# A graph-attention layer: turned K rows one by one behind groups of products, a new order on VectorE, and marker weights in unused columns of Q

**Profile.** One profiled execution on the slowest core, in us unless ns is written; L12 is line 12 of the kernel. 1 busy time (PEld: TensorE's weight loads), 2 busy tenths in 40 slices (PEclk: granted clock), 3 DMA queues, 4 the chain that ended last, 5 costly groups with the idle time before them and its releaser, 6 DMA issues.

```text
span 762.9 us, 13991 instructions
## 1 busy us (share of the span) xinstructions
PE 699.3 (92%) x4608; PEld 449.4 (59%) x4646; DVE 553.6 (73%) x1305; ACT 396.8 (52%) x940; POOL 403.9 (53%) x399
## 2 busy tenths in 40 slices
PE   0999599898999999998999999999999999999992
PEld 0544244744444655443767676666777787787870
DVE  4549849495423234235988898899999999999997
ACT  0320220122131212302898988998989987676760
POOL 1007778777777777777777777777810010010011
PEclk9999699998999999999999999999999999999997
DMA  7789796879737398600635454445373434252203
GB/s 239 168 283 359 283 333 215 299 248 349 255 129 255 130 307 294 244 4 4 225 127 213 142 198 156 184 127 210 112 264 117 146 133 158 102 185 102 97 2 135
DMA packets 69638, 143.67 MB, mean 188 GB/s; under 512 B 22187, under 2 KB 54251, under 8 KB 65599
## 3 DMA queue, kind: packets, MB, share of 16 engines
q1 hardware_dynamic: 47084, 119.42, 43.8%
q10 hardware_dynamic: 9136, 17.39, 7.0%
q0 software_dynamic: 13344, 5.92, 3.8%
HBM read 77.99 MB, written 64.80 MB: 187 GB/s over the span
## 4 chain that ended last, share of the span: by engine, by line
PE 73%; DVE 7%; SPq 6%; issue 5%; DMA 5%; ACT 1%; another core or an unknown queue 0%; ACTq 0%; DVEq 0%; POOLq 0%
PE bank L1023 17%; PE bank L1221 12%; PE bank L1261 11%; PE bank L1242 10%; PE bank L1017 9%; SPq L490 5%; PE bank L1285 4%; DMA V<-in_edge_attr_dram 3%; PE bank L1233 2%; DVE AR L1687 2%; PE bank L1130 2%; PE bank L1267 2%; PE bank L1081 1%; PE bank L1226 1%; DMA kv_rows<-AR 1%
## 5 line engine op out<-in xcount | busy, mean ns | idle before, releaser
L591 POOL DMA_INDIRECT w_tab<-pay,idx x330 | 342.9, 1039 | 154.0 <-issue 99.9
L852 ACT ACTIVATE AR<-AR,nmx 128x512 f32<-128x512 f32 (+1 forms) x180 | 118.5, 661 | 22.6 <-DVE nmx L1696 22.4
L1687 DVE CUSTOM_DVE_ANT_0 AR<-bank,AR,MX 128x512 f32<-128x512 f32 (+1 forms) x120 | 115.2, 987 | 9.0 <-remote 7.7
L1221 PE MATMUL bank<-KT,QT 64*128 64x512 f32 (+1 forms) x480 | 105.5, 540 | 6.1 <-ACT bank L860 2.7
L1017 PE MATMUL bank<-AR 128*128 128x512 f32 (+1 forms) x288 | 108.6, 537 | 2.1 <-issue 1.8
L1023 PE MATMUL bank<-AR 128*128 128x512 f32 x240 | 107.5, 603 | 2.5 <-ACT AR L780 2.5
L1261 PE MATMUL bank<-AR,V 128*64 128x128 f32 x1520 | 103.9, 276 | 0.0
L868 ACT ACTIVATE AR<-bank 128x512 f32<-128x512 f32 (+1 forms) x150 | 81.1, 562 | 22.7 <-PE bank L1242 22.2
L1261 PEld LDWEIGHTS bank<-AR,V 128*64 128x64 f32 x1520 | 86.7, 137 | 10.2 <-issue 10.1
L666 POOL DMA_INDIRECT AR<-kv_rows,xd x10 | 10.6, 1060 | 147.2 <-PE bank L1261 126.0
L1017 PEld LDWEIGHTS bank<-AR 128*128 128x128 f32 x288 | 56.0, 197 | 50.1 <-issue 46.7
(11 more groups left out here) (270 smaller groups left out, 958.6 us busy)
## 6 DMA issues: line engine op xcount, KB each, us to landing
w_tab<-ztile SPq DMA_DIRECT2D x20, 2280.0 KB, 14.3
AR<-w_tab SPq DMA_DIRECT2D x20, 2048.0 KB
AR<-w_tab SPq DMA_DIRECT2D x10, 1344.0 KB
w_tab<-ztile SPq DMA_DIRECT2D x3, 1800.0 KB
w_tab<-pay,idx POOLq DMA_INDIRECT x330
w_tab<-ztile SPq DMA_DIRECT2D x2, 1700.0 KB, 8.9
kv_rows<-AR ACTq DMA_DIRECT2D x9, 256.0 KB
kv_rows<-V ACTq DMA_DIRECT2D x9, 256.0 KB
```

What stands on the lines that cost most here:

```text
L591: pool.indirect_dma_start(out=w_tab, out_offset=bass.IndirectOffsetOnAxis(ap=idx[:, k, j:j + 1], axis=0), in_=pay[:, k % RING, j, :], in_o ...
L852: act.activation(ws[g][u % 4][hh][:, 0:n], ws[g][u % 4][hh][:, 0:n], ACT.Exp, bias=nmx[:, u % 4, hh:hh + 1], accum_out=DG[g][:, c, 2 * p + ...
L1221: last = mm(bs[hh][:, 0:m], qs[hh], KT[64 * hh:64 * hh + 64, p, d0:d0 + m], start=not over[hh], stop=over[hh] and g < 2, skip_group_check= ...
L1687: v.tensor_tensor_reduce(out=ws[g][u % 4][hh][:, 0:n], in0=use(("s", u, hh))[:, 0:n], in1=Wt[w % 2][:, 0:n, h], scale=1.0, scalar=MX[g - 1 ...
```

**Starting point.**

- median of 3: 767.35 us (766.72 to 768.77)
- profiled execution, its own time: 764.78 us
- its span: 762.9 us
- granted TensorE clock, mean: 0.978
- TensorE matmul busy: 699.3 us (92%)
- VectorE busy: 553.6 us (73%)
- ScalarE busy: 396.8 us (52%)
- GpSimd busy: 403.9 us (53%)
- chain that ended last: PE 73%, DVE 7%, SPq 6%

**Reference program.**

```python
x_norm = layernorm(x, ln_g, ln_b)                     # 1250 nodes x 512
q, k, v = (x_norm @ W + b for W, b in ((Wq, bq), (Wk, bk), (Wv, bv)))   # 8 heads of 64
ws = einsum('ehd,ehd->eh', q[origin], k[destination]) * SCALE * edge_weights   # 41250 edges
att = segment_softmax(ws, origin)
values = segment_sum(att[:, :, None] * v[destination], origin)
gnn = x + (values @ W1 + b1) @ W2 + b2
mq, mk = elu(x @ mWq + mbq) + 1, elu(x @ mWk + mbk) + 1   # the "mix", linear attention
mix = (mq @ (mk.T @ mv) / (mq @ mk.sum(0))) @ mWp + mbp
x = x + gnn + mix                                     # then a shifter on some columns
```

**Patch.** The K rows are turned one by one, each behind a group of products named in `K_BEHIND`: rows 0 and 1 behind groups of Q of the second piece, 2 and 3 behind K, 4 and 5 behind V of it, 6 to 8 in the third piece, and row 9 behind a group of the mix's Q. ScalarE's copies follow the same table, and the order of the transposing banks (`TAU`) with them. TensorE waits ahead of the mix only for the copies of the turned inputs, not for all K rows. VectorE interleaves its searches and copies otherwise. The weights for `marker_check` are loaded directly behind the edges, ahead of the first emptying, into columns 512 to 1216 of `QT`, in place of the memory of `V`; ScalarE's first write of these columns waits for the check. VectorE's wait for the stored K rows goes behind the first piece of the mix's Q.

```diff
-TAU = [("x", 0, k) for k in range(KC)]
-for _j, (_t0, _n) in enumerate(PIECES):
-    if _j < 2:
-        TAU += [("x", _j + 1, k) for k in range(KC)]
-    TAU += [("k", _t0 + i) for i in range(_n)]
+K_BEHIND = {("q", 1, 1): 0, ("q", 1, 3): 1, ("k", 1, 1): 2, ("k", 1, 3): 3, ("v", 5): 4, ("v", 7): 5,
+            ("q", 2, 3): 6, ("k", 2, 3): 7, ("v", 9): 8, ("mq", 0, 1): 9}
+TAU = [("x", 0, k) for k in range(KC)] + [("x", 1, k) for k in range(KC)] + [("k", 0), ("k", 1)]
+TAU += [("x", 2, k) for k in range(KC)] + [("k", t) for t in range(2, NT)]
...
-        wchk = V[0:QL, 0:6, :].rearrange("p t d -> p (t d)")[:, 0:330 * H].rearrange("p (t h) -> p t h", h=H)
+        wchk = QT[0:QL, :, 4 * P:4 * P + 704]
...
             sp.dma_start(sWk, wv(Wk)).then_inc(s_w4[1], 16)
             load_edges()
+            rows = w_edge.rearrange("(p t) h -> p (t h)", p=QL)
+            sp.dma_start(wchk[:, 0:3, :], rows[:, 0:3 * 704].rearrange("p (m c) -> p m c", m=3)).then_inc(s_chk, 16)
+            sp.dma_start(wchk[:, 3, 0:528], rows[:, 3 * 704:E // QL * H]).then_inc(s_chk, 16)
             for k in range(3):
                 load_weights_of_edges(k)
                 empty(k)
-            sp.wait_ge(s_idx, 1)
-            sp.dma_start(wchk, w_edge.rearrange("(p t) h -> p t h", p=QL)).then_inc(s_chk, 16)
...
# ScalarE, take_q
+                    if j == 1 and m == 0:
+                        act.wait_ge(s_ck, 1)
                     act.activation(QT[:, m, t0 * P:(t0 + n) * P], bank[2 + r % 4][:, 0:n * P], ACT.Identity,
                                    bias=qbias[:, m:m + 1], scale=SCALE).then_inc(s_pf[r % 4], 1)
+                    if ("q", j, m) in K_BEHIND:
+                        k_rows(K_BEHIND["q", j, m])
...
-                t0, n = PIECES[j]
-                for t in range(t0, t0 + n):
+                for t in ((), (2, 3, 4, 5), (7, 8))[j]:
                     k_rows(t)
...
# ScalarE, mix_q
+                    if ("mq", j, m) in K_BEHIND:
+                        k_rows(K_BEHIND["mq", j, m])
...
# TensorE: qk, row_proj, k_rows
+                    if (what, j, m) in K_BEHIND:
+                        k_rows(K_BEHIND[what, j, m])
...
+                if (what, t) in K_BEHIND:
+                    k_rows(K_BEHIND[what, t])
...
                 take(tau)
+                for m in range(KC):
+                    taken(pe, ("k", t // 4, m))
...
-                for m in range(KC):
-                    taken(pe, ("k", j, m))
-                for i in range(n):
-                    k_rows(t0 + i)
...
                 if j == 0:
-                    pe.wait_ge(s_ta, len(TAU))
+                    pe.wait_ge(s_ta, TAU_OF["x", 2, KC - 1] + 1)
...
# VectorE
             def marker_check():
-                dve.wait_ge(s_chk, 16)
-                ch.link(v.tensor_scalar(zeq[:, :, :].rearrange("p k j -> p (k j)"), wchk[:, :, 0], EMPTY, None, ALU.is_equal))
+                dve.wait_ge(s_chk, 32)
+                z = zeq[:, :, :].rearrange("p k j -> p (k j)")
+                v.tensor_scalar(z[:, 0:264].rearrange("p (m t) -> p m t", m=3), wchk[:, 0:3, 0:704:H], EMPTY, None, ALU.is_equal)
+                v.tensor_scalar(z[:, 264:330], wchk[:, 3, 0:528:H], EMPTY, None, ALU.is_equal).then_inc(s_ck, 1)
+                dve.wait_ge(s_ck, 1)
                 ch.link(v.tensor_reduce(viol[:, 6:7], zeq, AX.XY, ALU.max))
...
             detect(0)
-            detect(1)
             order_checks()
             for m in range(KC):
                 take_k(0, m)
-                detect(2 + m)
+            detect(1)
+            marker_check()
             moments(2)
             take_x(1)
             fold_row()
-            marker_check()
-            for t in range(4):
-                take_v(t)
-                if t == 1:
-                    normed(2)
-                detect(6 + t)
-            for m in range(KC):
+            take_v(0)
+            take_v(1)
+            normed(2)
+            detect(2)
+            take_v(2)
+            detect(3)
+            take_v(3)
+            for k in range(4, 10):
+                detect(k)
+            take_k(1, 0)
+            take_x(2)
+            for m in range(1, KC):
                 take_k(1, m)
-                detect(10 + m)
-            take_x(2)
+                detect(9 + m)
             for t in range(4, 8):
                 take_v(t)
-                detect(10 + t)
-            for m in range(KC):
-                take_k(2, m)
-                detect(18 + m)
-            for t in range(8, NT):
-                take_v(t)
+                detect(9 + t)
+            detect(17)
+            detect(18)
+            take_k(2, 0)
+            take_k(2, 1)
+            detect(19)
+            take_k(2, 2)
+            take_k(2, 3)
+            detect(20)
+            take_v(8)
+            detect(21)
+            take_v(9)
             place_checks()
...
             dve.wait_ge(s_pr, PROJ_OF["v", NT - 1] + 1)
-            for i in range(2):
-                dve.wait_ge(s_kvst[i], 16 * NT // 2)
-            for i in range(2):
-                ch.link(v.memset(VM[i][:, :, HD:HV], 1.0))
             for j, (t0, n) in enumerate(PIECES):
                 mix_q(j)
+                if j == 0:
+                    for i in range(2):
+                        dve.wait_ge(s_kvst[i], 16 * NT // 2)
+                    for i in range(2):
+                        ch.link(v.memset(VM[i][:, :, HD:HV], 1.0))
```

More of the change, by code:

```diff
@@ L364, in gps_layer @@
         s_chk = sem("weights_to_check_loaded")
+        s_ck = sem("weights_checked")
         s_kvx = [sem(f"loser_rows_loaded{i}") for i in range(3)]
```

**Forecast.** Between 60 and 200 us TensorE, streaming projections back to back, was taken to set the end. Waits of 12.4 us plus 3.5 of slow clock made 15.9, less about 1.3 given back: 14.6 us saved, 752.7 us, between 747 and 759.

**After the run.** The edit saved 1.8% of the run time.

The changed kernel takes 753.2 us (751.75 to 756.6, 8 runs) against 767.4 us (764.53 to 770.36, 8 runs) before: ratio 0.9819, 95% interval 0.9796 to 0.9841, 14.2 us less.

What follows compares the result with a forecast made beforehand.

Steps and rivals of the forecast that it cites:

- The waits of the K rows go: TensorE's stops at turned rows 2 and 3, in the second piece and ahead of the mix products vanish: 12.4 us.
- each copy has its time: With K rows turned one by one, about 7 us apart, their copies no longer hold TensorE; reason given for 15.9 us.
- The slow clock behind the waits goes: TensorE's half-clock products behind the first standstill (2.4 us) and slow ones in the second piece (1.1) vanish: 3.5 us.
- VectorE's new order keeps up in its 24 us of slack: Between 48 and 160 us VectorE has some 24 us of slack, so its new order should keep up.
- The way it would have been slower: V and K copies behind searches hold TensorE's banks, 5 us in three places, clock halved again: 771 us; slower, chance 0.03.
- 1.3 us given back ahead of the losers' totals: VectorE needs 16 us from last V copy to losers' totals; TensorE now comes about 1.3 us before them.
- The sum: All savings less what is given back: 14.6 us, for 752.7 us expected; faster by over 0.3%, chance 0.94.
- The scatter starts 5 us later, off the path: GpSimd's scatter begins some 5 us later behind the marker load, without holding up the kernel's end.

**Why the prediction was right.**

Forecast were 752.7 us, in a range of 747 to 759, and a saving of 14.6 us; measured are 753.2 us and 14.2.

The main cause, by the runs: TensorE no longer stands for PSUM banks and V copies between 74 and 86 us, which had kept it waiting 8.8 us and run its next 32 products at half clock for part of the time (2.4 us). What sets that standstill is when VectorE ends the first copy of V: at 84.0 us before, near 70 after. Two of the three parts bring that about, the marker load and VectorE's order: the marker load alone saved 7.5 us (759.8), the load with VectorE's order 10.5 us (756.9), all three 14.2. The spread rows alone saved 2.2 us (765.1), and load and rows without the order 4.9 us (762.5), less than the load alone; rows and order without the load lost 14.6 us (779.9 against 765.2 in that series), because VectorE then stood 19.6 us at the check.

- *The waits of the K rows go, 4.14 + 4.65 + 1.75 + 1.83 = 12.4 us.* Right as a sum: none is left in the trace of the changed kernel. But the step gave the reason as "each copy has its time", and that was the smaller half. With the rows spread and nothing else TensorE stood 7.58 us at the same place for V's copy; the bank is wanted by Q's next group as well. Early V copies were the condition, and they came from load and order.
- *The slow clock behind the waits goes, 3.5 us.* Right: the granted clock between 80 and 90 us rose from 0.50 to 1.00. Some luck is in it: behind the new wait of 1.97 us for the third piece's inputs the changed kernel's next 16 products took 7.03 us, while in the traces of the four other kernels with spread rows they took 8.73 us behind the same wait (1.93 to 2.01 us).
- *VectorE's new order keeps up in its 24 us of slack.* Right: VectorE's searches for duplicates, placed ahead of copies, never held TensorE. The way it would have been slower, V and K copies behind runs of searches, did not come.
- *1.3 us given back ahead of the losers' totals.* The size was about right, 1.72 us, the cause wrong: VectorE had issued the totals' reduction at 157.16 us, and TensorE waited until 159.19 for the mix's V weights, whose load took 12.1 us instead of 9.1.
- *Not in the sum:* 1.97 + 0.39 us of new waits ahead of the third piece's turned inputs, behind ScalarE's row copy and the 1.6 us of its two DMA issues; against them some 5 us in small things, V's first products 0.8 us sooner (chance, by the spread of the other kernels), 1.1 us of short waits, the rest transposes that had run slowly and K row 9, which now comes later. So 18.5 us were saved up to the first product of the mix (161.60 to 143.13), where the forecast had 15.9, and 15.9 up to the last projections (342.15 to 326.30), where it had 14.6.
- *Not in the sum:* the entry of the attention. With the spread rows TensorE waits for K's groups ahead of every row, 28 times more than it has to. All four kernels with these waits showed a second stall of 2.0 to 2.2 us at the entry and took 28.1 to 28.5 us from the last pair of projections to the first product with V; with the 28 waits taken away it was 23.9 us. Of the kernels without spread rows that of before took 23.9 and the two others 25.5 us, with one stall and slow products. In the two profiled executions the entry took back 4.6 of the 15.9 us.
- *The sum.* In the two profiled executions it comes out at 14.6 + 1.3 - 4.6 = 11.3 us, 1.3 us being the unforeseen gain up to the last projections. That the medians still differ by 14.2 us is because the profiled execution of before lay 2.6 us under its own median and that of the changed kernel 0.3 us over its own; whether the fast entry is typical of before, no run shows. Mechanism and rough size were foreseen; the hit within half a microsecond is luck.
- *The scatter starts 5 us later, off the path.* It started 11.9 us later (70.07 for 58.22), and was just off the path: the 285th of its 330 instructions, the last that the second group of tiles needs, began at 447.8 us instead of 441.5, and the first load of that group waited 1.3 us for it. With the 28 waits gone and the entry 4.6 us shorter it waited 6.2 us and VectorE 2.0 us; 1.8 us of that wait came from a scatter that was itself later (449.6 us). So what is gained ahead of that point from here on is partly lost at it.

Open: how much the kernel without redundant waits really gains (751.4 against 753.2 us, but from series whose times of before differ by 2.2 us, and with the wait at the second group in it); why the entry of the two kernels with blocks of rows and an early marker load ran at half clock and that of before did not; and why the load alone gave 7.5 us where its standstill and slow products explain about 6 and the two profiled executions differ by 4.4.

**What to carry to other kernels.**

When one late copy holds up several users, moving one of them away only shows the next: ask of every bank whose copy frees it, and make that copy early first. Parts of such a change do not add: here the spread rows changed the time by -2.2 us alone, +2.7 with the load and -3.7 with load and order. Look in the traces where the difference arises: up to the last projections the rows changed the start by -3.3, +0.5 and -7.2 us, and made the entry of the attention longer by 4.3, 2.8 and 3.0 us. When the critical engine is made faster, look up how much margin each parallel stream (here a scatter) has at the point where its result is read, not where it starts.

**What the runs showed of the hardware.**

Ahead of the attention every engine's program tests the flag and jumps over the code of the general case. There TensorE stalled for 2.0 to 2.2 us with nothing in the profile to release it, in all eight kernels of this study. A second stall of the same length stood inside the first scores in the four kernels with 28 more waits in the stream before it; with these taken away it was 0.97 us and behind the first scores. Products at half speed came with the second stall, 5 in 2.92 us where 8 had taken 1.99, but also with the first alone: 8 in 3.65 us with the marker load alone and in 3.64 with load and order. The Trainium skill, Runtime: NRT & Kernel Launch, section Instruction fetch mechanics, says that the sequencer refills its instructions in blocks of 256 and that a taken branch outside of what is held must wait for a fetch. The traces agree in that the first stall comes behind the jump and the second moves with the position; that they are fetches no run here shows, and the first may as well be the reading of the flag ahead of the jump.

A load of marker weights of 1.3 MB, put ahead of the emptying, moved GpSimd's first scatter by 11.9 us, more than twice the 5 us of the forecast. In the five kernels with the early load the scatter began at 68.4 to 70.9 us, in the three without it at 57.6 to 58.4.
